# A Mamba-2 layer on one Trainium2 core: the scans of a block in two runs of two, with eight score slots

## The chip, the cores and the metric

The kernel runs on one core of a Trainium2 chip. The metric is the device time of one execution in microseconds (us), as the median of several executions. A kernel is made of five instruction streams that run beside each other and meet only at semaphores: TensorE (PE: matmuls, with its weight loads listed as PEld), VectorE (DVE), ScalarE (ACT), GpSimd (POOL) and SyncE (SP, which here only issues DMAs). Each stream is worked off strictly in its written order, so an instruction that waits holds up everything behind it on its own engine.

## What is computed

A Mamba-2 style mixer with 128 heads of 64 channels, 8 groups and a state of 128, on 4 sequences of 256 tokens with hidden size 512, then a gated feed-forward layer, each with a residual and a layer norm. Cut to what matters here:

```python
zxbcdt = hidden_states @ in_proj_w.T                 # gate | x | B | C | dt
xBC = silu(causal_conv(xBC, 4 taps) + conv_b)
xs = x * dt[..., None]
L  = exp(segment_sum(A * dt))                        # decay from token j to token i
Y  = (C B^T * L) @ xs  (+ the same across chunks)    # per head
y  = Y + D * x
y  = y * silu(gate)
y  = rms_norm per group of 1024 channels, * norm_w
out = y @ out_proj_w.T
x = layernorm(x + out);  x = layernorm(x + ffn(x))
```

The kernel computes the whole sequence of 256 tokens as one piece: per head and sequence, a 256x256 lower triangle of decayed scores times `xs`. That product is called a scan below.

## The kernel before

**Tiling.** The 8192 inner channels are worked off in 64 blocks `k` of 128 channels (two heads), 8 blocks to a group `g`, 8 groups. A block holds all 1024 tokens, in two halves `q` of 512 (two sequences each). Projections are split in two fp32r parts for precision: `w_hi`, `w_lo`, `x_hi`, `x_lo`, three products for each of four chunks of 128 of the hidden size.

**TensorE, per block** (`one`, L1104 ff., loops from L1154 on). There are four `unit`s of 12 matmuls of 512 columns (`project`, L1001): `unit(k+10, par, 0)` and `1` give the x half 0 and half 1 of the *next* block into PSUM banks `ip[0]` and `ip[1]`, `2` and `3` give its gate halves into the same two banks. There are four `scan`s, one for each sequence `b` (L1098): each multiplies `xs` by the decayed scores `m_sb`, two heads on two 64-column tiles of the array, into `yp`. There are two `turn`s (L1076): four transposes each of the next block's activated x into `tr`. The order is: unit 0, scan 0, unit 1, scan 1, unit 2, turn 0, scan 2, unit 3, turn 1, scan 3.

**ScalarE, per block.** `decay(k, b)` writes exp of the decay for both heads of sequence `b` into the two slots of `df` in PSUM (L512 with 256 columns, L514 with 128), each slot only after the score that used it two before is done. Besides: the first convolution tap `x_tap0` (L441), `x_tanh` (L446), `gate_tanh` (L487), the scaling of the output weights and their high part (L528, L536), and `split_hi`, the high part of the weights of block `k+2` (L423).

**VectorE, per block.** `score(k, b, h)` (L788) multiplies `df` by the group's scores `g_sb` into `m_sb`, which has four slots. `x_tap` (L691) adds taps 1 to 3 in place and, with the third, frees the bank `ip[q]` for TensorE. `x_silu` (L697), `gate` (L750, frees the bank again), `x_times_dt` (L757, reads `tr`, writes `xs`), `y_skip` (L795, adds `D*x` to a finished half of `yp`).

**GpSimd, per block.** The low parts `wo_lo` (L386) and `w_lo` (`split_lo`, L317, and the small L320), and `gated(k, q)` (L381), the product of y and gate.

**Group end** (`burst`): the output projection of the group's 1024 channels (L1148), eight token tiles, with the sum of squares: ACT squares (L560), DVE reduces (L841), PE sums over partitions (L1141).

**What sets the order.** Nothing but the written order in each stream and semaphores against counts. Each bank `ip[q]` is filled and emptied twice per block, so unit 2 waits for the third tap of half 0, unit 3 for the third tap of half 1, and the next block's units 0 and 1 for the two gates.

Of the kernel before, what the change touches and what calls it, by code (L numbers as in the profile page):

```python
# [49 lines left out]
def build(nc, hid_t, hid_n, dt_pack, bc_pack, in_pack, out_pack, gu_pack, down_pack, ffn_scale,  # L50
# [4 lines left out]
    with ExitStack() as ctx:  # L55
# [33 lines left out]
        m_sb = sb("m_sb", [P, 4, SC])  # L89
# [62 lines left out]
        block = ctx.enter_context(nc.Block())  # L152

        def group_loop(engine):

            return nc.Fori(0, NG - 1, engines=bass.OrderedEngineSet([engine.engine]), hint_back_edge=True)

# [150 lines left out]
        def _(pool):  # L308
# [86 lines left out]
            with group_loop(pool) as g:  # L395
                with pool.Fori(0, GB // 2) as pair:
                    for par in range(2):
                        one(g * GB + pair * 2 + par, par, pair * 2 + par, g)
                inverse_roots(g)
# [11 lines left out]
        def _(act):  # L411
# [112 lines left out]
            def one(k, par, kk, g, ahead=2, last=False):  # L524
                nxt = 1 - par
                decay(k, 0)
                act.wait_ge(wo_in[par], (k - par) * 8 + 16)
# [13 lines left out]
                decay(k, 2)  # L541
                if ahead == 2:
                    split_hi(k + 11, nxt)
                if ahead:
                    gate_tanh(k + 1, 0, nxt)
                decay(k, 3, heads=(0,))
                if ahead:
                    x_tanh(k + 1, 1, nxt)
                decay(k, 3, heads=(1,))
                if last:  # L550
                    y_hi(g, 0)
                if ahead:
                    gate_tanh(k + 1, 1, nxt)
                if last:
                    y_hi(g, 1)

            def burst(g, final=False):
                def square(t):
                    act.wait_ge(red_done, g * TT + (t + 1))
                    act.activation(sq[:, :, :], y_sb[:, :, t * P:(t + 1) * P], ACT.Square).then_inc(sq_done, 1)  # L560

                square(0)
# [3 lines left out]
                for t in range(TT):  # L566
                    if t + 1 < TT:
                        y_hi(g, 2 * t + 2)
                        square(t + 1)
# [90 lines left out]
        def _(dve):  # L660
# [120 lines left out]
            x_times_dt(0, 1, 0)  # L781

            def score(k, b, h):
# [14 lines left out]
            def one(k, par, g, ahead=True, last=False):  # L798
# [4 lines left out]
                for b in (1, 2):  # L803
                    if ahead:
                        x_tap(k + 1, b - 1, 1, nxt)
                        if b == 2:
                            x_silu(k + 1, 0, nxt)
                    score(k, b, 0)
                    if ahead:
                        x_tap(k + 1, b - 1, 2, nxt)  # L810
                    score(k, b, 1)
                    if ahead:
                        x_tap(k + 1, b - 1, 3, nxt)
                if ahead:
                    x_times_dt(k + 1, 0, nxt)
                score(k, 3, 0)
                dve.wait_ge(wo_in[par], (k - par) * 8 + 16)
                if last:
                    y_skip(k, 0, par)
                if ahead:  # L820
                    x_silu(k + 1, 1, nxt)
                score(k, 3, 1)
                if ahead:
                    gate(k + 1, 0, nxt)
                if not last:
                    y_skip(k, 0, par)
                    gate(k + 1, 1, nxt)
                    x_times_dt(k + 1, 1, nxt)
# [439 lines left out]
```

## Time and profile before

| | |
|---|---|
| median of 3 executions | 1769.61 us (1769.25 to 1770.24) |
| the profiled execution, its own time | 1771.14 us |
| its span, first to last instruction | 1769.3 us |
| PE busy | 1725.4 us, 98% of the span |
| DVE busy | 1313.5 us, 74% |
| ACT busy | 992.0 us, 56% |
| POOL busy | 540.4 us, 31% |
| mean granted TensorE clock | 0.995 of full speed |
| DMA | 159.58 MB, mean 90 GB/s |

The busy share of TensorE counts an instruction from its start to its modelled end, and matmuls overlap: one of 512 columns is listed as 0.40 us long, while the next one starts 0.23 us after it. What a matmul costs is therefore read from the distance between two starts, not from its length. VectorE and ScalarE instructions overlap by about 0.1 us in the same way.

### The profile page before, as it was taken

Reading aid. Unit: us, or ns where it says so; the run is one execution under the profiler, and the core shown is the slowest. Engines: PE = TensorE matmul, PEld = TensorE weight load, DVE = VectorE, ACT = ScalarE, POOL = GpSimd, SP = SyncE. Lnnn points to the kernel's source line nnn. Section 1 sums busy time; section 2 is a strip of 40 time slices with the busy share of each in tenths; the row PEclk is TensorE's granted clock in tenths of the full one; section 3 lists DMA queues with packets and bytes.
Section 4 is the critical chain, followed back from the end, with each engine's and each line's share of the span. In section 5 each row is a group of like instructions: output and inputs, shape, how many; then the busy total and the mean of one; then the engine's idle time right before and its main releaser. Section 6 shows DMA issues by size and latency. Waiting matters only on the chain.

```text
span 1769.3 us, 33348 instructions
## 1 busy us (share of the span) xinstructions
PE 1725.4 (98%) x8672; PEld 1307.2 (74%) x8672; DVE 1313.5 (74%) x2040; ACT 992.0 (56%) x1985; POOL 540.4 (31%) x460
## 2 busy tenths in 40 slices
PE   7798999999999999999999999999999999899998
PEld 5687777777777777777777777777777777688876
DVE  5987788688868886888688868886888678873235
ACT  5355676467646764675477547654765476532221
POOL 2544443144313431343134313431343134210000
PEclk9999999999999999999999999999999999999999
DMA  4125444054405440544054405440543054202100
GB/s 155 60 90 160 128 117 118 13 129 119 113 13 130 120 110 13 131 123 107 13 133 121 107 13 133 120 107 16 131 121 106 18 130 112 72 34 66 43 24 36
DMA packets 175551, 159.58 MB, mean 90 GB/s; under 512 B 68896, under 2 KB 151072, under 8 KB 175392
## 3 DMA queue, kind: packets, MB, share of 16 engines
q1 hardware_dynamic: 175520, 159.22, 34.2%
q8 instruction: 13, 0.21, 0.0%
q14 instruction: 18, 0.15, 0.0%
HBM read 150.23 MB, written 8.91 MB: 90 GB/s over the span
## 4 chain that ended last, share of the span: by engine, by line
PE 83%; issue 4%; ACT 1%; DVE 1%; POOL 1%; ACTq 0%; POOLq 0%; DVEq 0%
PE ip L1001 46%; PE ip L1148 20%; PE yp L1098 10%; PE ip L1205 3%; PE tr L1076 3%; DVE red L841 1%; POOL work L381 1%; PE yp L1141 1%; ACT df L514 0%; ACT df L512 0%; DVE work L750 0%; ACT work L487 0%; ACT yt_hi L522 0%; ACT wo_hi L536 0%; PE tr L1122 0%
## 5 line engine op out<-in xcount | busy, mean ns | idle before, releaser
L1001 PE MATMUL ip<-x_hi,w_hi 128*128 128x512 f32 x1264 | 527.8, 418 | 3.3 <-DVE xc L691 1.7
L1001 PE MATMUL ip<-x_hi,w_lo 128*128 128x512 f32 x1264 | 502.5, 398 | 0.0
L1001 PE MATMUL ip<-x_lo,w_hi 128*128 128x512 f32 x1264 | 500.3, 396 | 0.0
L691 DVE SCALAR_TENSOR_TENSOR xc<-ip,prm,xc 128x510 f32<-128x510 f32 (+2 forms) x432 | 319.7, 740 | 166.9 <-ACT xc L441 165.7
L1001 PEld LDWEIGHTS ip<-x_hi,w_hi 128*128 128x128 f32 x1264 | 237.8, 188 | 91.5 <-issue 43.8
L1001 PEld LDWEIGHTS ip<-x_hi,w_lo 128*128 128x128 f32 x1264 | 238.7, 189 | 56.6
L788 DVE SCALAR_TENSOR_TENSOR m_sb<-df,g_sb 128x384 f32<-128x384 f32 x512 | 276.4, 550 | 5.2 <-ACT df L514 2.6
L1001 PEld LDWEIGHTS ip<-x_lo,w_hi 128*128 128x128 f32 x1264 | 239.8, 190 | 47.1
L441 ACT ACTIVATE xc<-ip,prm 128x512 f32<-128x512 f32 x144 | 111.9, 777 | 237.2 <-PE ip L1001 224.2
L512 ACT ACTIVATE df<-cum_i,neg_cum_j 128x256 f32<-128x256 f32 x512 | 239.2, 467 | 7.2 <-issue 5.5
L381 POOL TENSOR_TENSOR work<-work 128x512 f32 (+1 forms) x128 | 170.1, 1329 | 220.2 <-DVE work L795 219.4
L1098 PE MATMUL yp<-m_sb,xs 128*64 128x256 f32 (+1 forms) x2048 | 223.0, 339 | 5.3 <-DVE m_sb L788 5.3
L317 POOL TENSOR_TENSOR w_lo<-w_raw,w_hi 128x1024 fp32r<-128x1024 f32 x71 | 157.4, 2216 | 230.6 <-ACT w_hi L423 230.6
L1148 PE MATMUL ip<-wo_hi,yt_hi 128*128 128x512 f32 x512 | 206.9, 412 | 0.8 <-ACT yt_hi L522 0.8
L1098 PEld LDWEIGHTS yp<-m_sb,xs 128*64 128x64 f32 x2048 | 124.4, 136 | 110.0 <-issue 70.1
L522 ACT CAST yt_hi<-work 128x512 fp32r<-128x512 f32 x128 | 79.3, 620 | 222.2 <-PE ip L1148 207.3
L1148 PE MATMUL ip<-wo_hi,yt_lo 128*128 128x512 f32 x512 | 200.1, 399 | 0.0
L1148 PE MATMUL ip<-wo_lo,yt_hi 128*128 128x512 f32 x512 | 199.8, 398 | 0.0
L514 ACT ACTIVATE df<-cum_i,neg_cum_j 128x128 f32<-128x128 f32 x512 | 182.9, 357 | 0.0
L386 POOL TENSOR_TENSOR wo_lo<-wo_raw,wo_hi 128x512 f32 (+1 forms) x64 | 76.2, 1191 | 240.1 <-ACT wo_hi L536 240.1
L841 DVE TENSOR_REDUCE red<-sq 128x128 f32<-128x1024 f32 x64 | 127.3, 1989 | 11.7 <-ACT sq L560 11.5
L487 ACT ACTIVATE work<-ip 128x512 f32<-128x512 f32 x128 | 76.3, 597 | 104.3 <-PE ip L1001 98.4
(113 smaller groups left out, 2082.3 us busy)
## 6 DMA issues: line engine op xcount, KB each, us to landing
w_raw<-in_pack SPq DMA_DIRECT2D x64, 514.5 KB, 3.6
wo_raw<-out_pack SPq DMA_DIRECT2D x64, 257.0 KB, 3.6
cum_i<-cum_scratch SPq DMA_DIRECT2D x128, 128.0 KB, 2.4
cum_i<-cum_scratch SPq DMA_DIRECT2D x128, 112.0 KB, 2.4
cum_i<-cum_scratch SPq DMA_DIRECT2D x128, 96.0 KB, 2.2
cum_i<-cum_scratch SPq DMA_DIRECT2D x128, 80.0 KB, 2.2
cum_i<-cum_scratch SPq DMA_DIRECT2D x128, 64.0 KB, 2.3
g_scratch<-work SPq DMA_DIRECT2D x8, 768.0 KB, 3.7
```

Source lines behind the costliest of these rows:

```text
L317: pool.tensor_tensor(r(w_lo[:, par, 0:cols]), w_raw[:, par, 0:cols], w_hi[:, par, 0:cols], ALU.subtract).then_inc(w_lo_done, 1)
L381: pool.tensor_tensor(y_sb[:, bass.ds(kk, 1), o], x_act[:, par, o].unsqueeze(1), g_act[:, par, o].unsqueeze(1), ALU.mult).then_inc(y_mul, 1)
L441: act.activation(xc[:, buf, :], bank, ACT.Identity, bias=prm[:, par, col + 4:col + 5], scale=prm[:, par, col + 3:col + 4]).then_inc(tap0_d ...
L512: act.activation(df[:, u % 2, 0:L], cum_i[:, b // 2, h, b % 2, 0:L], ACT.Exp, bias=neg_cum_j[:, 2 * b, head])
L514: act.activation(df[:, u % 2, L:SC], cum_i[:, b // 2, h, b % 2, L:SC], ACT.Exp, bias=neg_cum_j[:, 2 * b + 1, head]).then_inc(exp_done, 1)
L522: act.copy(r(yt_hi[:, c % 2, :, :]), y_sb[:, b0:b0 + 4, t * P:(t + 1) * P]).then_inc(yhi_done, 1)
L691: dve.scalar_tensor_tensor(o[:, :, s:], i[:, :, :L - s], prm[:, par, col + 3 - s:col + 4 - s], o[:, :, s:], ALU.mult, ALU.add).then_inc(co ...
L788: dve.scalar_tensor_tensor(m_sb[:, u % 4, :], df[:, u % 2, 0:SC], 1.0, g_sb[:, b, :], ALU.min, ALU.mult).then_inc(m_done, 1)
L841: dve.tensor_reduce(red[:, :], sq[:, :, :].rearrange("p k t -> p t k"), AX.X, ALU.add).then_inc(red_done, 1)
L1001: last = pe.matmul(bank, r(w[:, par, at:at + P]), r(x[:, c, q * HALF:(q + 1) * HALF]), start=(n == 0), stop=(n == 3 * KC - 1))
L1098: last = pe.matmul(yp[h * HD:(h + 1) * HD, q, o + j * P:o + L], xs[:, par, 2 * b + j, h * HD:(h + 1) * HD], m_sb[:, (2 * b + h) % 4, cols] ...
L1148: last = pe.matmul(ip[:, t % 2, :], r(y[:, c % 2, i, :]), r(w[:, b0 + i, :]), start=(c % 2 == 0 and (i, n) == (0, 0)), stop=(c % 2 == 1 an ...
```

## The change

`m_sb` gets eight slots in place of four, one for each sequence and head. TensorE's order in a block becomes: unit 0, unit 1, scan 0, scan 1, unit 2, turn 0, unit 3, turn 1, scan 2, scan 3. VectorE, ScalarE and GpSimd issue the same instructions as before in another order; `y_skip(k, 1)` and `x_times_dt(k, 1)` move from the end of a block into the next one, and a block's `y_skip` waits for the scans of its half counted with another offset. In a group's last block GpSimd multiplies half 0 before it splits weights, and ScalarE squares the first token tile before the last `gate_tanh`; after the last block VectorE reduces the squares ahead of the gate. Cut to its core:

```diff
-        m_sb = sb("m_sb", [P, 4, SC])
+        m_sb = sb("m_sb", [P, 8, SC])
# GpSimd
-            def one(k, par, kk, g, ahead=True):
+            def one(k, par, kk, g, ahead=True, last=False):
...
+                if last:
+                    gated(k, 0, par, kk, g)
                 if ahead:
                     split_lo(k + 11, 1 - par, 1024, 5)
-                gated(k, 0, par, kk, g)
+                if not last:
+                    gated(k, 0, par, kk, g)
                 gated(k, 1, par, kk, g)
# ScalarE
                 decay(k, 0)
+                decay(k, 1)
...
                 if ahead:
                     act.wait_ge(prm_done, k + 11)
                     x_tap0(k + 1, 0, nxt)
-                decay(k, 1)
...
+                decay(k, 2)
                 if ahead:
                     act.wait_ge(y_mul, k * 2 + 1)
                     x_tap0(k + 1, 1, nxt)
                     x_tanh(k + 1, 0, nxt)
-                decay(k, 2)
                 if ahead == 2:
                     split_hi(k + 11, nxt)
-                if ahead:
-                    gate_tanh(k + 1, 0, nxt)
-                decay(k, 3, heads=(0,))
+                decay(k, 3)
                 if ahead:
                     x_tanh(k + 1, 1, nxt)
-                decay(k, 3, heads=(1,))
+                    gate_tanh(k + 1, 0, nxt)
                 if last:
                     y_hi(g, 0)
+                    y_hi(g, 1)
+                    square(g, 0)
                 if ahead:
                     gate_tanh(k + 1, 1, nxt)
-                if last:
-                    y_hi(g, 1)
# VectorE
-                dve.scalar_tensor_tensor(m_sb[:, u % 4, :], df[:, u % 2, 0:SC], 1.0, g_sb[:, b, :],
+                dve.scalar_tensor_tensor(m_sb[:, u, :], df[:, u % 2, 0:SC], 1.0, g_sb[:, b, :],
-                dve.wait_ge(diag_done, k * 4 + (2 * q + 4))
+                dve.wait_ge(diag_done, k * 4 + (2 * q + 6))
+            def one(k, par, g, ahead=True, first=False, last=False):
                 nxt = 1 - par
                 dve.wait_ge(g_in, g * 16 + 16)
                 score(k, 0, 0)
                 score(k, 0, 1)
+                if not first:
+                    y_skip(k - 1, 1, nxt)
+                score(k, 1, 0)
+                score(k, 1, 1)
+                x_times_dt(k, 1, par)
+                if ahead:
+                    x_tap(k + 1, 0, 1, nxt)
+                    x_tap(k + 1, 0, 2, nxt)
+                    x_tap(k + 1, 0, 3, nxt)
+                score(k, 2, 0)
+                score(k, 2, 1)
+                if ahead:
+                    x_tap(k + 1, 1, 1, nxt)
+                    x_silu(k + 1, 0, nxt)
+                    x_tap(k + 1, 1, 2, nxt)
                 score(k, 3, 0)
+                if ahead:
+                    x_tap(k + 1, 1, 3, nxt)
                 dve.wait_ge(wo_in[par], (k - par) * 8 + 16)
+                y_skip(k, 0, par)
                 if ahead:
                     x_silu(k + 1, 1, nxt)
+                    x_times_dt(k + 1, 0, nxt)
+                    gate(k + 1, 0, nxt)
                 score(k, 3, 1)
                 if not last:
                     gate(k + 1, 1, nxt)
...
                 rest(0)
                 rest(1)
+                sum_squares(0)
                 if not final:
                     gate(g * GB + GB, 1, 0)
-                sum_squares(0)
-                if not final:
-                    x_times_dt(g * GB + GB, 1, 0)
                 y_skip(g * GB + (GB - 1), 1, 1)
# TensorE
             def one(k, par, g, ahead=True):
+                for j in range(2):
+                    pe.wait_ge(out_free, g * TT + (j + 1))
+                    if ahead:
+                        unit(k + 10, par, j)
                 pe.wait_ge(ms_done, g * TT + 1)
-                for b in range(BATCH):
-                    if b < 2:
-                        pe.wait_ge(out_free, g * TT + (b + 1))
-                    if b > 0:
-                        scan(k, b - 1, par)
-                    if ahead:
-                        unit(k + 10, par, b)
-                        if b >= 2:
-                            turn(k + 1, b - 2, 1 - par)
-                scan(k, BATCH - 1, par)
+                scan(k, 0, par)
+                scan(k, 1, par)
+                if ahead:
+                    for q in range(2):
+                        unit(k + 10, par, 2 + q)
+                        turn(k + 1, q, 1 - par)
+                scan(k, 2, par)
+                scan(k, 3, par)
```

## Rows read from the trace of the kernel before

**Rows 1.** Page, part 1: busy time, share of the span, instructions, per engine.

```profile
PE 1725.4 (98%) x8672; PEld 1307.2 (74%) x8672; DVE 1313.5 (74%) x2040; ACT 992.0 (56%) x1985; POOL 540.4 (31%) x460
```

**Rows 2.** PE's waits: line waited for, us in total, times, longest.

```profile
PE yp L1141 <- DVE red L841: 5.6, 7, 0.8
PE yp L1098 <- DVE m_sb L788: 5.3, 4, 2.5
```

**Rows 3.** Timeline of PE, a steady block: start, us, operation, count.

```profile
612.89 0.60 PE L1076 MATMUL tr<-ident,work 128*128 128x128 f32 x4
613.41 0.87 PE L1098 MATMUL yp<-m_sb,xs 128*64 128x256 f32 x8
614.22 0.50 PE L1001 MATMUL ip<-x_hi,w_hi 128*128 128x512 f32 x1
614.55 0.40 PE L1001 MATMUL ip<-x_lo,w_hi 128*128 128x512 f32 x1
...
616.90 0.40 PE L1001 MATMUL ip<-x_hi,w_lo 128*128 128x512 f32 x1
617.23 0.87 PE L1098 MATMUL yp<-m_sb,xs 128*64 128x256 f32 x8
...
629.50 0.87 PE L1098 MATMUL yp<-m_sb,xs 128*64 128x256 f32 x8
```

**Rows 4.** The same scan as at 613.41, from its second pair on.

```profile
613.68 0.60 PE L1098 MATMUL yp<-m_sb,xs 128*64 128x256 f32 x6
```

**Rows 5.** Timeline of PE in the last burst: a turn with matmuls behind it.

```profile
1562.32 0.60 PE L1122 MATMUL tr<-ident,acc 128*128 128x128 f32 x4
1562.67 0.48 PE L1148 MATMUL ip<-wo_hi,yt_hi 128*128 128x512 f32 x1
1562.99 0.39 PE L1148 MATMUL ip<-wo_lo,yt_hi 128*128 128x512 f32 x1
```

**Rows 6.** Timeline of ACT, a steady block; in brackets idle time and what ended it.

```profile
617.42 0.78 ACT L441 ACTIVATE xc<-ip,prm 128x512 f32<-128x512 f32 x1 [1.75 <-PE ip L1001]
618.10 0.47 ACT L512 ACTIVATE df<-cum_i,neg_cum_j 128x256 f32<-128x256 f32 x1
...
618.79 0.46 ACT L512 ACTIVATE df<-cum_i,neg_cum_j 128x256 f32<-128x256 f32 x1
...
623.80 1.04 ACT L423 CAST w_hi<-w_raw 128x1024 fp32r<-128x1024 f32 x1
```

**Rows 7.** Timeline of DVE; the first row from the start of the kernel.

```profile
41.70 1.52 DVE L691 SCALAR_TENSOR_TENSOR xc<-ip,prm,xc 128x508 f32<-128x508 f32 x2
...
614.92 0.74 DVE L795 SCALAR_TENSOR_TENSOR work<-work,wo_raw,yp 128x512 f32<-128x512 f32 x1
...
618.23 0.75 DVE L691 SCALAR_TENSOR_TENSOR xc<-ip,prm,xc 128x510 f32<-128x510 f32 x1 [1.64 <-ACT xc L441]
618.90 0.55 DVE L788 SCALAR_TENSOR_TENSOR m_sb<-df,g_sb 128x384 f32<-128x384 f32 x1
619.36 0.74 DVE L691 SCALAR_TENSOR_TENSOR xc<-ip,prm,xc 128x508 f32<-128x508 f32 x1
...
622.70 0.68 DVE L697 SCALAR_TENSOR_TENSOR work<-work,xc 128x512 f32<-128x512 f32 x1
623.30 0.55 DVE L788 SCALAR_TENSOR_TENSOR m_sb<-df,g_sb 128x384 f32<-128x384 f32 x1
```

**Rows 8.** Timeline of POOL and DVE where a silu meets a GpSimd operation.

```profile
53.84 2.34 POOL L317 TENSOR_TENSOR w_lo<-w_raw,w_hi 128x1024 fp32r<-128x1024 f32 x1
54.34 2.38 DVE L697 SCALAR_TENSOR_TENSOR work<-work,xc 128x512 f32<-128x512 f32 x1
...
613.69 1.28 POOL L381 TENSOR_TENSOR work<-work 128x512 f32 x1 [1.82 <-DVE work L795]
```

**Rows 9.** Timeline, first block of a group: PE's first matmul, DVE's first scores.

```profile
694.36 0.39 PE L1001 MATMUL ip<-x_hi,w_hi 128*128 128x512 f32 x1
...
695.59 1.02 DVE L788 SCALAR_TENSOR_TENSOR m_sb<-df,g_sb 128x384 f32<-128x384 f32 x2 [0.28 <-issue]
```

More of the change, by code:

```diff
@@ L150, in late_down @@
             return x_hi[:, n - LATE, 0:HID], x_lo[:, n - LATE, 0:HID]
-        block = ctx.enter_context(nc.Block())
         def group_loop(engine):
             return nc.Fori(0, NG - 1, engines=bass.OrderedEngineSet([engine.engine]), hint_back_edge=True)
+        block = ctx.enter_context(nc.Block())
         def r(ap):
@@ L395, in _ @@
             with group_loop(pool) as g:
-                with pool.Fori(0, GB // 2) as pair:
+                with pool.Fori(0, GB // 2 - 1) as pair:
                     for par in range(2):
                         one(g * GB + pair * 2 + par, par, pair * 2 + par, g)
+                one(g * GB + (GB - 2), 0, GB - 2, g)
+                one(g * GB + (GB - 1), 1, GB - 1, g, last=True)
                 inverse_roots(g)
@@ L540, in one, with square @@
                     x_tanh(k + 1, 0, nxt)
-                decay(k, 2)
                 if ahead == 2:
                     split_hi(k + 11, nxt)
-                if ahead:
-                    gate_tanh(k + 1, 0, nxt)
-                decay(k, 3, heads=(0,))
+                decay(k, 3)
                 if ahead:
                     x_tanh(k + 1, 1, nxt)
-                decay(k, 3, heads=(1,))
+                    gate_tanh(k + 1, 0, nxt)
                 if last:
                     y_hi(g, 0)
+                    y_hi(g, 1)
+                    square(g, 0)
                 if ahead:
                     gate_tanh(k + 1, 1, nxt)
-                if last:
-                    y_hi(g, 1)
+            def square(g, t):
+                act.wait_ge(red_done, g * TT + (t + 1))
+                act.activation(sq[:, :, :], y_sb[:, :, t * P:(t + 1) * P], ACT.Square).then_inc(sq_done, 1)
             def burst(g, final=False):
[L558 to L562, printed above, removed]
                 if final:
@@ L568, in burst @@
                         y_hi(g, 2 * t + 2)
-                        square(t + 1)
+                        square(g, t + 1)
                         y_hi(g, 2 * t + 3)
@@ L780, in _ @@
             x_times_dt(0, 0, 0)
-            x_times_dt(0, 1, 0)
             def score(k, b, h):
@@ L802, in one @@
                 score(k, 0, 1)
-                for b in (1, 2):
-                    if ahead:
[L805 to L813, printed above, removed]
-                if ahead:
-                    x_times_dt(k + 1, 0, nxt)
+                if not first:
[3 more added lines that the diff above has]
+                x_times_dt(k, 1, par)
+                if ahead:
+                    x_tap(k + 1, 0, 1, nxt)
[7 more added lines that the diff above has]
+                    x_tap(k + 1, 1, 2, nxt)
                 score(k, 3, 0)
+                if ahead:
+                    x_tap(k + 1, 1, 3, nxt)
                 dve.wait_ge(wo_in[par], (k - par) * 8 + 16)
-                if last:
-                    y_skip(k, 0, par)
+                y_skip(k, 0, par)
                 if ahead:
                     x_silu(k + 1, 1, nxt)
+                    x_times_dt(k + 1, 0, nxt)
+                    gate(k + 1, 0, nxt)
                 score(k, 3, 1)
-                if ahead:
-                    gate(k + 1, 0, nxt)
                 if not last:
-                    y_skip(k, 0, par)
                     gate(k + 1, 1, nxt)
-                    x_times_dt(k + 1, 1, nxt)
-                    y_skip(k, 1, par)
             def burst(g, final=False):
@@ L903, in _ @@
             with group_loop(dve) as g:
+                one(g * GB, 0, g, first=True)
                 with dve.Fori(0, GB // 2 - 1) as pair:
-                    for par in range(2):
-                        one(g * GB + pair * 2 + par, par, g)
-                one(g * GB + (GB - 2), 0, g)
+                    for i in range(2):
+                        one(g * GB + pair * 2 + (1 + i), 1 - i, g)
                 one(g * GB + (GB - 1), 1, g, last=True)
                 burst(g)
+            one(NBLK - GB, 0, NG - 1, first=True)
             with dve.Fori(0, GB // 2 - 1) as pair:
-                for par in range(2):
-                    one(pair * 2 + ((NG - 1) * GB + par), par, NG - 1)
-            one(NBLK - 2, 0, NG - 1)
+                for i in range(2):
+                    one(pair * 2 + ((NG - 1) * GB + 1 + i), 1 - i, NG - 1)
             one(NBLK - 1, 1, NG - 1, ahead=False, last=True)
@@ L988, in _ @@
         def _(pe):
-            pe.sem_inc(diag_done, 2)
+            pe.sem_inc(diag_done, 4)
             pe.sem_inc(out_done, FIRST)
@@ L1099, in scan @@
                                          xs[:, par, 2 * b + j, h * HD:(h + 1) * HD],
-                                         m_sb[:, (2 * b + h) % 4, cols], start=(j == 0), stop=(j == 1),
+                                         m_sb[:, 2 * b + h, cols], start=(j == 0), stop=(j == 1),
                                          skip_group_check=True)
```

2 lines of the change are left out of this document (removed).

## The prediction, made before the changed kernel was run

> **What bounds the kernel now.** I read the page's busy shares first, then TensorE's waits, then one steady block on TensorE, and only then the other engines beside it. TensorE is busy 98% of the span, the next engine 74% [rows 1]. Inside the seven groups that loop, its only listed wait is for the sum of squares, seven times 0.8 us, 5.6 us in all; another 5.3 us lie before the four scans of the very last block, which has no projections to hide behind [rows 2]. So in 63 of 64 blocks TensorE waits for nobody, and only fewer or tighter TensorE slots can shorten them. The question is whether its 16.09 us per block (613.41 to 629.50) are all work. They are not [rows 3]. Matmuls of 512 columns start 0.235 us apart (ten intervals from 614.55 to 616.90). But a scan starts 0.33 us after the last of them (616.90 to 617.23), 0.10 more; the first matmul after a scan takes 0.33 (614.22 to 614.55), again 0.10 more. A turn of four transposes is listed with 0.60, its last transpose with 0.27, so they start 0.11 apart and should take 0.44 in all; the scan starts 0.52 after the turn, 0.08 to 0.09 more. A scan takes 0.81 up to the unit behind it. Its first pair (two heads, side by side) takes 0.27 until 613.68; the rest is listed to 614.28, its last pair starts 0.27 before that, at 614.01, and 0.21 pass until the unit [rows 4]. Between second and last pair lie 0.33, one pair of 256 columns (0.22) and one of 128 (0.11). Bare work is thus 2 x 0.22 + 2 x 0.11 = 0.65: 0.05 to 0.06 too much at the first pair, 0.10 after the last. Around each scan I count 0.09 + 0.055 + 0.10 + 0.10 = 0.345 us that is no work. Check: 48 x 0.235 + 2 x 0.44 + 4 x 0.65 + 4 x 0.345 = 16.14, against 16.09.
>
> **Part 1: two borders per block less.** The change sets four lone scans into two pairs, so two entries and two exits go: 2 x 0.345 = 0.69 us per block. It adds two seams that the trace doesn't show: scan behind scan, and turn 0 directly before unit 3. The second has near kin: in the last burst a turn at 1562.32 has its next matmul at 1562.67 and the one after at 1562.99 [rows 5]; 0.67 less one interval of 0.235 is 0.435, the bare turn. That seam costs 0.00. For scan behind scan the nearest rows are pair behind pair in a scan, at no extra cost [rows 4], and a scan entered from something else, 0.09 + 0.055 = 0.145. Both sides of the new seam have the same 64-column form, with nothing different between them but a semaphore that has long been reached, so I take 0.00 and keep 0.145 as the bound, 2 x 63 x 0.145 = 18 us. It can't be below nothing, as 0.65 are already bare intervals. The gain: 63 x 0.69 = 43.5 us.
>
> The rows show the extra time wherever 64-column and 128-column matmuls meet, and none between turn and unit, though there data and line change too [rows 3, 5]. The Trainium skill says of this (TensorEngine Tiling (Array Packing), Key Properties) that changing the tiling mode drains the engine and changing only the tile does not. The trace agrees with its 0.2 us on either side of a scan; by that rule the seam between scans is free and the sum stays 43.5, by the other bound it would be 25.
>
> **Part 2: can the others keep up with 15.4 us?** VectorE and ScalarE issue the same instructions. I lay one block out from unit 0's first matmul at 0. TensorE: unit 1 at 2.9, scans at 5.8 and 6.5, unit 2 at 7.3, turn 10.2, unit 3 at 10.5, turn 13.4, scans 13.9 and 14.6, next block 15.4. ScalarE starts 0.52 after a unit's last matmul (616.90 to 617.42), so tap 0 of half 0 starts at 0.33 + 10 x 0.235 + 0.52 = 3.2 and that of half 1 at 6.0; it lasts 0.78, and VectorE follows 0.03 later (618.23) [rows 6, 7]. The tight chain is the one that empties both banks. VectorE's three taps of half 0 now stand one behind the other, each needing the one before. Such a pair is listed with 1.52, of which the second is 0.74, so 0.78 apart, where a tap before a score takes 0.67; 0.1 more for each of two. They start at 4.0, 4.8 and 5.6; the third ends at 6.3, before unit 2 at 7.3. Then (score 0.46, silu 0.60 [rows 7]): scores 6.2 and 6.7, tap 7.15 (its tap 0 ended at 6.8), silu 7.8, tap 8.4, score 9.1, tap 9.55 to 10.3. Unit 3 wants to start at 10.5: 0.2 to spare, the smallest margin of the walk, kept by nothing else. The score at 9.1 needs an exp that follows on ScalarE tap 0 at 6.0 (0.68 to the next, 617.42 to 618.10), tanh (0.5) and the weights' high part at 7.2 (1.04 listed, 0.95 to the next); two exps take 0.69 per head (618.10 to 618.79) [rows 6]; from 8.15 it is done at 8.9. All else has over 1 us. y_skip 0 at 10.2 (0.66) is followed by silu, x_times_dt and gate (0.6 each) and a score to 13.2, and scan 3 needs it at 14.6. The gate of half 1 waits for unit 3's tanh and ends at 15.0. The moved y_skip and x_times_dt stand with four scores between -0.4 and 2.9, ahead of the tap at 4.0, and unit 1 needs that gate only at 2.9. GpSimd's product for the moved y_skip ends near 2.8 (1.3 us [rows 8]), before ScalarE's wait for it at 6.0. On SyncE the load of output weights now waits for that y_skip too, 2 us later in the block, with the next decay rows behind it; they are needed 12 us later. m_sb's eight slots only take waits away. Steady blocks: no stall.
>
> **Part 3: ends of groups.** In a group's last block GpSimd's product of half 0 no longer stands behind the split, so y_hi and the first square are done near 14.3, not after the burst began; VectorE reduces before the gate. The reduced squares are due one chunk (2.9 us) after 15.4 and come near 17.2, even if VectorE's first difference waits out a GpSimd operation. So the 5.6 us of [rows 2] go; what is then late is nothing, as the next squares have had over 2 us. A group's first block is worse off. Its first score starts 1.2 us after the first matmul (694.36 to 695.59 [rows 9]), not 0.4 before it. ScalarE, which now has both decays ahead of tap 0, must follow two scores: exps to 3.2, then the weights' scaling (0.6), so tap 0 starts at 3.8 and not 3.2. The chain ends at 10.9, unit 3 is 0.5 late, in eight blocks: 4 us given back (0 to 8). The last block I leave at its 5.3 us of waits: y_skip and x_times_dt enter it, while its scores can begin sooner (1 us either way).
>
> **Sum.** -43.5 - 5.6 + 4 = -45 us. The profiled execution of 1771.14 us (span 1769.3 and 1.8 around it) would become 1726; it lay 1.5 above the median, so the median goes from 1769.6 to 1724.5. My own range for this case is 1716 (first blocks lose nothing, the last block gains) to 1733.
>
> **The rivals.** (a) *A seam or the tap chain costs.* Either scan behind scan costs its bound, 18 us, or the chain ends more than 0.2 us late and unit 3 waits. Being 0.4 late on it costs 0.2 in each of 63 blocks, 13 us. Against: the rows on both sides; for: the 0.2 margin is smaller than any in the kernel before. Time 1733 to 1745. (b) *Slower: silu falls behind GpSimd.* At 53.84 GpSimd began a split of 2.34 us; VectorE's silu, which reads two SBUF operands, began at 54.34 and is listed with 2.38 where it takes 0.68 elsewhere [rows 7, 8]. It ended 0.54 after GpSimd. In the new order silu of half 0 starts at 7.8 and the split starts when ScalarE's high part is done, 7.2 + 1.04 = 8.3. VectorE is 0.5 ahead. If it arrives later than that, silu ends at 8.3 + 2.0 + 0.54 = 10.8, the two taps and a score behind it at 12.6, and unit 3 is 2.1 us late in every block: -0.69 + 2.1 = +1.4, times 63 is 89 us, less the 5.6: about 1855. It needs only half a microsecond on VectorE. The Trainium skill names the same conflict (GPSIMD Engine Reference, Specifications): SBUF interfaces shared with VectorE when an instruction there has two SBUF inputs; the trace agrees, 2.38 us against 0.68. Silu of half 1, at 10.9, meets the product on GpSimd (1.3 us) almost to the tenth; if it loses, it ends at 12.8 and the chain behind it at 14.5, just before 14.6, at no cost. (c) *It doesn't do what it says*: the 0.345 belong to each scan and not to the border, so only the ends of groups move: 1768 to 1772.
>
> **How the numbers follow.** Forecast 0.67, (a) 0.20, (b) 0.07, (c) 0.06. The likeliest gives 1724.5. The range takes the forecast's own bounds and nearly all of (a): 1716 to 1743, leaving about 0.15 outside. A difference of 0.2%, 3.5 us, is about what a measurement of this kernel can tell from none. Faster: forecast, (a) and a third of (c), 0.89; same 0.04; slower 0.07.
>
> **What would show it.** In the changed profile the second scan of a run starts 0.7 after the first and its first pair takes 0.22, not 0.27; a block takes 15.4 us; TensorE's list of waits has none on L691, or only eight of about 0.5; that on L841 is gone; silu (L697) of half 0 stays at 0.68 us. A period of 15.7 would speak for the seam, waits on L691 for the chain, and a silu of 2 us or more for (b). If scans keep 0.81 us each, part 1 is wrong.

## The result and the profile after

The changed kernel takes 1723.66 us (1723.11 to 1724.46) beside 1769.86 us for the kernel before on the same chip, a ratio of 0.974 with a 95% interval of 0.9725 to 0.9754: 46.2 us less, forecast were 45. The profiled execution spans 1721.3 us, 48.0 less than the one of before; what the other 1.8 us are is told with the sum below.

The first view is the page of the changed kernel: its span and busy times, and the group of the scans in part 5 (the lines moved: L1000 is the unit, L1097 the scan, L1075 the turn, L693 the tap, L699 the silu, L789 the score, L842 the reduction, L1142 the sum over partitions, L1149 the output projection).

```profile
span 1721.3 us, 33238 instructions
PE 1683.4 (98%) x8672; PEld 1310.6 (76%) x8672; DVE 1328.6 (77%) x2040; ACT 993.8 (58%) x1985; POOL 549.8 (32%) x460
...
L1097 PE MATMUL yp<-m_sb,xs 128*64 128x256 f32 (+1 forms) x2048 | 196.5, 334 | 3.7 <-DVE m_sb L789 3.7
```

Instructions are the same number on every engine as in [rows 1], TensorE's busy share is 98% before and after, and yet 42 us of its busy time are gone. In the steady blocks that is the whole of the change: TensorE had no waits there to lose, its own slots became tighter.

The timeline of TensorE in one steady block, start, length, operation and count, shows where:

```profile
579.47 1.52 PE L1097 MATMUL yp<-m_sb,xs 128*64 128x256 f32 x16
580.92 0.50 PE L1000 MATMUL ip<-x_hi,w_hi 128*128 128x512 f32 x1
...
586.73 1.52 PE L1097 MATMUL yp<-m_sb,xs 128*64 128x256 f32 x16
588.18 0.50 PE L1000 MATMUL ip<-x_hi,w_hi 128*128 128x512 f32 x1
...
591.09 0.60 PE L1075 MATMUL tr<-ident,work 128*128 128x128 f32 x4
591.45 0.48 PE L1000 MATMUL ip<-x_hi,w_hi 128*128 128x512 f32 x1
591.76 0.39 PE L1000 MATMUL ip<-x_lo,w_hi 128*128 128x512 f32 x1
...
594.85 1.52 PE L1097 MATMUL yp<-m_sb,xs 128*64 128x256 f32 x16
```

Two scans take 1.45 us up to the next unit (579.47 to 580.92), where two lone ones took 2 x 0.81 = 1.62 [rows 3, 4]. Outside these times a lone scan costs another 0.19 us (before its first pair, and in the first matmul behind it), and that too is paid once less. 579.47 to 594.85 is a block: 15.38 us against 16.09. A turn is followed by a unit 0.36 us after its start, as in [rows 5]. Within a pair of scans nothing marks the border between them: the second scan starts 0.70 us after the first and 0.11 after the last pair in front of it, the distance that the 128-column pairs of one scan have among themselves.

TensorE's waits in the changed kernel, in total, times, longest:

```profile
...
PE yp L1097 <- DVE m_sb L789: 3.7, 4, 1.8
PE ip L1000 <- DVE xc L693: 2.9, 3, 1.7
...
PE tr L1075 <- DVE work L699: 0.7, 1, 0.7
```

The seven waits for the reduced squares [rows 2] are gone from the list, and there is a new one for a silu. The last block's waits for scores are 3.7 us where they were 5.3. Of the three waits for the taps, the longest (1.7) lies ahead of the first group and is in the kernel before as well, and 1.04 belong to one late block, told of below. The wait that was forecast for a group's first block isn't in this list: it stands on the weight load ahead of unit 3's first matmul, 0.36 to 0.40 us in each of the six groups between the first and the last.

The other engines' walk through a block can be laid beside the one in the prediction. Unit 0 starts at 580.92. DVE, ACT and POOL in that block:

```profile
584.12 0.78 ACT L446 ACTIVATE xc<-ip,prm 128x512 f32<-128x512 f32 x1 [0.69 <-PE ip L1000]
584.94 2.31 DVE L693 SCALAR_TENSOR_TENSOR xc<-ip,prm,xc 128x510 f32<-128x510 f32 x3 [0.96 <-ACT xc L446]
...
587.16 1.01 DVE L789 SCALAR_TENSOR_TENSOR m_sb<-df,g_sb 128x384 f32<-128x384 f32 x2
...
588.09 0.74 DVE L693 SCALAR_TENSOR_TENSOR xc<-ip,prm,xc 128x510 f32<-128x510 f32 x1
588.12 1.03 ACT L428 CAST w_hi<-w_raw 128x1024 fp32r<-128x1024 f32 x1
588.75 0.68 DVE L699 SCALAR_TENSOR_TENSOR work<-work,xc 128x512 f32<-128x512 f32 x1
...
589.24 2.47 POOL L317 TENSOR_TENSOR w_lo<-w_raw,w_hi 128x1024 fp32r<-128x1024 f32 x1 [2.52 <-ACT w_hi L428]
...
590.47 0.73 DVE L693 SCALAR_TENSOR_TENSOR xc<-ip,prm,xc 128x506 f32<-128x506 f32 x1
...
591.90 0.69 DVE L699 SCALAR_TENSOR_TENSOR work<-work,xc 128x512 f32<-128x512 f32 x1
592.04 1.71 POOL L381 TENSOR_TENSOR work<-work 128x512 f32 x1
```

Counted from 580.92: tap 0 at 3.2 (forecast 3.2), the three taps from 4.0 (4.0), the scores at 6.2 (6.2), tap 1 of half 1 at 7.2 (7.15), the silu at 7.8 (7.8), GpSimd's split at 8.3 (8.3), the chain's last tap at 9.55 (9.55), done at 10.3, and unit 3 at 591.45, that is 10.5 (10.5). The margin of 0.2 us holds. The last two rows are silu of half 1 and GpSimd's product, which met "almost to the tenth" in the prediction: the silu came first by 0.14 us and took its usual 0.69.

### The profile page after: what moved, and what is told of

The parts are those of the page before. It is cut to its first block, busy times and chain, and to the rows that moved or that the text cites. A ratio compares the mean times of both kernels' runs of the same rounds, so it can differ in the third digit from the quotient of the medians.

```text
span 1721.3 us, 33238 instructions
## 1 busy us (share of the span) xinstructions
PE 1683.4 (98%) x8672; PEld 1310.6 (76%) x8672; DVE 1328.6 (77%) x2040; ACT 993.8 (58%) x1985; POOL 549.8 (32%) x460
## 4 chain that ended last, share of the span: by engine, by line
PE 84%; DVE 3%; issue 2%; ACT 1%; DVEq 0%; POOL 0%; ACTq 0%; POOLq 0%
PE ip L1000 46%; PE ip L1149 21%; PE yp L1097 10%; PE ip L1206 3%; PE tr L1075 3%; DVE xc L693 1%; DVE m_sb L789 1%; PE yp L1142 1%; ACT wo_raw L534 0%; ACT xc L446 0%; ACT df L519 0%; PE tr L1123 0%; ACT df L517 0%; DVE red L842 0%; DVEq L788 0%
## 5 line engine op out<-in xcount | busy, mean ns | idle before, releaser
L1000 PE MATMUL ip<-x_hi,w_hi 128*128 128x512 f32 x1264 | 519.6, 411 | 5.1 <-DVE xc L693 2.9
L1000 PE MATMUL ip<-x_hi,w_lo 128*128 128x512 f32 x1264 | 500.7, 396 | 0.0
L1000 PE MATMUL ip<-x_lo,w_hi 128*128 128x512 f32 x1264 | 499.7, 395 | 0.0
L693 DVE SCALAR_TENSOR_TENSOR xc<-ip,prm,xc 128x510 f32<-128x510 f32 (+2 forms) x432 | 320.2, 741 | 72.1 <-ACT xc L446 65.0
L381 POOL TENSOR_TENSOR work<-work 128x512 f32 (+1 forms) x128 | 197.1, 1540 | 331.8 <-DVE work L796 329.5
L1000 PEld LDWEIGHTS ip<-x_hi,w_hi 128*128 128x128 f32 x1264 | 237.6, 188 | 77.0 <-issue 22.2
L789 DVE SCALAR_TENSOR_TENSOR m_sb<-df,g_sb 128x384 f32<-128x384 f32 x512 | 271.3, 550 | 19.2 <-ACT df L519 11.9
L1000 PEld LDWEIGHTS ip<-x_hi,w_lo 128*128 128x128 f32 x1264 | 238.1, 188 | 57.7
L1000 PEld LDWEIGHTS ip<-x_lo,w_hi 128*128 128x128 f32 x1264 | 238.5, 189 | 49.3
L317 POOL TENSOR_TENSOR w_lo<-w_raw,w_hi 128x1024 fp32r<-128x1024 f32 x71 | 162.6, 2290 | 149.4 <-ACT w_hi L428 149.4
L1149 PE MATMUL ip<-wo_hi,yt_hi 128*128 128x512 f32 x512 | 206.8, 412 | 0.9 <-DVE yt_lo L836 0.7
L1097 PE MATMUL yp<-m_sb,xs 128*64 128x256 f32 (+1 forms) x2048 | 196.5, 334 | 3.7 <-DVE m_sb L789 3.7
L1149 PE MATMUL ip<-wo_lo,yt_hi 128*128 128x512 f32 x512 | 199.4, 397 | 0.0
L1149 PE MATMUL ip<-wo_hi,yt_lo 128*128 128x512 f32 x512 | 199.2, 397 | 0.0
L1097 PEld LDWEIGHTS yp<-m_sb,xs 128*64 128x64 f32 x2048 | 127.5, 137 | 75.8 <-issue 37.5
L842 DVE TENSOR_REDUCE red<-sq 128x128 f32<-128x1024 f32 x64 | 127.5, 1992 | 11.7 <-ACT sq L562 11.5
L451 ACT ACTIVATE work<-xc 128x512 f32<-128x512 f32 x160 | 100.0, 625 | 55.2 <-DVE xc L693 55.0
```

The costliest lines, as they stand in the source:

```text
L317: pool.tensor_tensor(r(w_lo[:, par, 0:cols]), w_raw[:, par, 0:cols], w_hi[:, par, 0:cols], ALU.subtract).then_inc(w_lo_done, 1)
L381: pool.tensor_tensor(y_sb[:, bass.ds(kk, 1), o], x_act[:, par, o].unsqueeze(1), g_act[:, par, o].unsqueeze(1), ALU.mult).then_inc(y_mul, 1)
L451: act.activation(dst, xc[:, buf, :], ACT.Tanh).then_inc(tanh_done, 1)
L693: dve.scalar_tensor_tensor(o[:, :, s:], i[:, :, :L - s], prm[:, par, col + 3 - s:col + 4 - s], o[:, :, s:], ALU.mult, ALU.add).then_inc(co ...
L789: dve.scalar_tensor_tensor(m_sb[:, u, :], df[:, u % 2, 0:SC], 1.0, g_sb[:, b, :], ALU.min, ALU.mult).then_inc(m_done, 1)
L842: dve.tensor_reduce(red[:, :], sq[:, :, :].rearrange("p k t -> p t k"), AX.X, ALU.add).then_inc(red_done, 1)
```

## The experiments

The ratios are to the kernel before on the same chip. It took 1769.61 to 1769.86 us on every chip used here, so that times of different runs can be set against each other to a few tenths of a us.

**Is it the border or the scan?** The first run puts turn 1 between the two scans of the second run.

```diff
-                    for q in range(2):
-                        unit(k + 10, par, 2 + q)
-                        turn(k + 1, q, 1 - par)
+                    unit(k + 10, par, 2)
+                    turn(k + 1, 0, 1 - par)
+                    unit(k + 10, par, 3)
                 scan(k, 2, par)
+                if ahead:
+                    turn(k + 1, 1, 1 - par)
                 scan(k, 3, par)
```

> The changed kernel with turn 1 put between scan 2 and scan 3 (TensorE's order only). Theory: the lost time lies at every border between 64-column and 128-column matmuls, so one run of two scans becomes two lone scans again and costs 0.345 us in each of 63 blocks, 22 us: about 1745 us, block period 15.73. Somewhat less (1740) if transposes hide their weight load behind a scan. Rival: the extra time belongs to each scan as such, or to a run of scans standing behind a turn; then nothing changes, 1724 us.

Measured: 1741.48 us (1740.67 to 1742.59), ratio 0.9843 (0.9827 to 0.9860); 18 us more than the changed kernel, with the same instructions on every engine and all other orders unchanged. TensorE's timeline of that kernel:

```profile
592.78 1.52 PE L1097 MATMUL yp<-m_sb,xs 128*64 128x256 f32 x16
...
600.47 0.87 PE L1097 MATMUL yp<-m_sb,xs 128*64 128x256 f32 x8
601.27 0.66 PE L1075 MATMUL tr<-ident,work 128*128 128x128 f32 x4
601.86 0.87 PE L1097 MATMUL yp<-m_sb,xs 128*64 128x256 f32 x8
...
608.47 1.52 PE L1097 MATMUL yp<-m_sb,xs 128*64 128x256 f32 x16
```

592.78 to 608.47 is 15.69, so 0.30 per block. The scan before the turn is back at 0.80, and the turn behind a scan is listed with 0.66 in place of 0.60: 0.06 more, and not the 0.10 of a matmul of 512 columns. In the timeline of weight loads the turn's first load behind the scan starts together with its transpose (601.27), where behind a unit it starts 0.23 us ahead of it. That is the lower of the two ends expected. A lone scan's price is its borders.

**What makes the border?** In the kernel before, the scans were given the full width of the array, both heads' columns at once. The second head's product then overwrites the first's: the kernel leaves out half of the scans' result.

```diff
-                        last = pe.matmul(yp[h * HD:(h + 1) * HD, q, o + j * P:o + L],
-                                         xs[:, par, 2 * b + j, h * HD:(h + 1) * HD],
+                        last = pe.matmul(yp[:, q, o + j * P:o + L],
+                                         xs[:, par, 2 * b + j, :],
```

> The kernel before, with each scan matmul reading all 128 columns of xs and writing all 128 partitions of yp (64-column tiles are gone; the second head's product overwrites the first's, so the result of the scans is another one). The two heads can no longer run side by side, so a bare scan takes 1.30 us in place of 0.65. Theory: the borders come from the change of column form; they vanish with it, and the block period is 16.08 + 4 x (0.65 - 0.345) = 17.3 us, about 1847 us in all. Rival: they come from the change between fp32 and fp32r, or of the PSUM bank; then they stay, period 18.7 us and about 1935 us.

Measured: 1844.68 us (two executions, 1843.96 and 1845.40), ratio 1.0424. TensorE's timeline of that kernel:

```profile
615.14 0.60 PE L1076 MATMUL tr<-ident,work 128*128 128x128 f32 x4
615.57 1.47 PE L1098 MATMUL yp<-m_sb,xs 128*128 128x256 f32 x8
616.80 0.48 PE L1001 MATMUL ip<-x_hi,w_hi 128*128 128x512 f32 x1
...
624.01 0.39 PE L1001 MATMUL ip<-x_hi,w_lo 128*128 128x512 f32 x1
```

The scan now starts 0.43 us after the turn, not 0.52 [rows 3]. It takes 1.23 up to the unit, plus 0.32 to that unit's second matmul (617.12) less the usual 0.235, so 1.3 us, which is its bare work. The next scan starts at 624.25, 0.24 after the last matmul of the unit in front of it, where it took 0.33. All parts of the border have vanished, though data type (fp32 against fp32r), bank and source still change there, and the block takes 17.33 us for the 17.3 expected. It is the change between 64-column and 128-column matmuls that costs. The edit takes away two things at once, the narrow form and that two heads run side by side; which of them makes the border isn't parted by these runs. The Trainium skill (TensorEngine Tiling (Array Packing), Key Properties) says that changing the tiling mode drains TensorE; these rows agree, with 0.345 us around a lone scan in the 64-column form and none at full width.

**What were the other engines' orders for?** The kernel before with eight slots and TensorE's new order alone. The diff is TensorE's part and the slots of the change, nothing else.

```diff
+                for j in range(2):
+                    pe.wait_ge(out_free, g * TT + (j + 1))
+                    if ahead:
+                        unit(k + 10, par, j)
...
+                scan(k, 0, par)
+                scan(k, 1, par)
...
```

> The kernel before with eight slots and TensorE's new order alone; ScalarE, VectorE and GpSimd keep their old orders. Theory: the borders go (-43.5 us) but the old order interleaves exps and scores of sequence 1 with the taps, so the chain of half 1's third tap ends about 0.2 to 0.3 us after unit 3 could start, and the wait for the squares (5.6 us in all) stays: 1735 to 1750 us, waits of TensorE on the taps (L691) in every block. Rival: the other engines' orders matter little, 1729 us, without such waits.

Measured: 1741.43 us (1741.23 and 1741.64), ratio 0.9841, within the range expected. The place where it loses is in the timeline of TensorE's weight loads:

```profile
597.47 0.19 PEld L1001 LDWEIGHTS ip<-x_hi,w_hi 128*128 128x128 f32 x1 [0.21 <-DVE xc L691]
```

and in TensorE's waits:

```profile
PE yp L1143 <- DVE red L841: 6.0, 7, 0.9
```

Its blocks take 15.61 to 15.65 us, 0.24 over the changed kernel: 15 us in 63 blocks. The wait for the third tap does not show among the matmuls' waits, as I had expected it to, but on the weight load ahead of unit 3's first matmul, 0.21 us. The squares' wait of the group end is kept in full (6.0 us). TensorE's order alone thus brings 28 of the 46 us. Of the other 18, 15 are the tap chain; the rest is the group end, less what the new orders lose in a group's first block.

**Four slots.** The changed kernel, slots and the waits that guard them as before.

```diff
-        m_sb = sb("m_sb", [P, 8, SC])
+        m_sb = sb("m_sb", [P, 4, SC])
...
-                dve.scalar_tensor_tensor(m_sb[:, u, :], df[:, u % 2, 0:SC], 1.0, g_sb[:, b, :],
+                dve.scalar_tensor_tensor(m_sb[:, u % 4, :], df[:, u % 2, 0:SC], 1.0, g_sb[:, b, :],
...
-            pe.sem_inc(diag_done, 4)
+            pe.sem_inc(diag_done, 2)
...
```

> The changed kernel with four slots for the scores as before. The scores of sequence 2 must then wait until scan 0 is done, at about 6.9 us of the block in place of 6.2, 0.65 us later. Theory: the silu of half 0 then starts at 8.45 us, after GpSimd's split (8.3 us) has begun, is held until that ends, and unit 3 is some 2.2 us late in every block: 1840 to 1860 us, silu (L699) listed with over 2 us. Rival: silu isn't held, only the 0.65 us less the margin of 0.2 count: about 1753 us. Second rival: the slots don't matter, 1724 us.

Measured: 1867.69 us (1865.92 and 1869.46), ratio 1.0554 (1.0533 to 1.0575): 144 us slower than with eight slots, and slower than the kernel before. Timeline of a block of that kernel:

```profile
580.24 1.02 DVE L789 SCALAR_TENSOR_TENSOR m_sb<-df,g_sb 128x384 f32<-128x384 f32 x2 [0.50 <-PE yp L1097]
...
581.73 2.00 POOL L317 TENSOR_TENSOR w_lo<-w_raw,w_hi 128x1024 fp32r<-128x1024 f32 x1 [2.34 <-ACT w_hi L428]
581.83 2.44 DVE L699 SCALAR_TENSOR_TENSOR work<-work,xc 128x512 f32<-128x512 f32 x1
...
584.40 0.65 PE L1075 MATMUL tr<-ident,work 128*128 128x128 f32 x4 [0.65 <-DVE work L699]
...
586.10 0.50 PE L1000 MATMUL ip<-x_hi,w_hi 128*128 128x512 f32 x1 [1.05 <-DVE xc L693]
```

The two scores wait 0.50 us for scan 0. The silu starts 0.10 after GpSimd's split has begun (581.83 and 581.73) and is listed with 2.44 us; it ends 0.54 after the split. TensorE then waits twice. This is the prediction's rival (b), brought on by a wait of half a microsecond. It doesn't come in every block, as had been expected, but in 46: in a group's first block the silu is 0.24 us ahead of the split, in its last GpSimd's product stands ahead of the split, and at the very end there are no weights left to split. The time beyond the expected range has rows of its own, the matmuls behind the second wait:

```profile
586.66 0.40 PE L1000 MATMUL ip<-x_hi,w_lo 128*128 128x512 f32 x1
586.89 0.59 PE L1000 MATMUL ip<-x_hi,w_hi 128*128 128x512 f32 x1
587.28 0.63 PE L1000 MATMUL ip<-x_lo,w_hi 128*128 128x512 f32 x1
```

From 587.28 on they start 0.43 us apart and not 0.235, some 3.4 us long: the granted clock from 587 to 590 us is 0.50, the lower of TensorE's two clocks (1.2 in place of 2.4 GHz), after it had been idle for 0.65 and 1.05 us close together. Such a block takes 19.1 or 19.5 us where others of this kernel take 17.6 or 18.0. The trace has seventeen such stretches in the groups, about 26 us at 1.5 each; without them the kernel would lie near 1842 us, inside the range. The mean granted clock is 0.979, in the changed kernel it is 0.996.

**The hold alone.** The changed kernel with the silu one place later on VectorE, and the same with, besides, GpSimd's product ahead of its split (the second diff):

```diff
                     x_tap(k + 1, 1, 1, nxt)
-                    x_silu(k + 1, 0, nxt)
                     x_tap(k + 1, 1, 2, nxt)
+                    x_silu(k + 1, 0, nxt)
```

```diff
-                if last:
-                    gated(k, 0, par, kk, g)
+                gated(k, 0, par, kk, g)
                 if ahead:
                     split_lo(k + 11, 1 - par, 1024, 5)
-                if not last:
-                    gated(k, 0, par, kk, g)
```

> The changed kernel with VectorE's silu of half 0 one place later, behind tap 2 of half 1. It then would start at about 8.55 us of a block in place of 7.8, after GpSimd's split has begun at 8.3. Theory: it is held until the split ends at 10.3 and ends near 10.85 (listed with 2.3 us), the score and tap behind it end at 12.0, unit 3 is 1.5 us late in each of 63 blocks: about 1818 us. Rival: VectorE and GpSimd don't hinder each other here; the order costs at most 0.1 us for a tap right behind the one it needs: 1724 to 1728 us.

> As silu_late, but GpSimd does the product of half 0 ahead of the split in every block, so that the split runs from 12.3 to 14.3 us, away from both silus. Theory: the hold is gone and with it nearly all of the loss, 1722 to 1728 us, silu at 0.68 us. If silu_late lost its time to the order on VectorE and not to GpSimd, this kernel loses the same.

Measured: 1815.99 us (1815.60 and 1816.38), ratio 1.0258, and 1726.22 us (1725.99 and 1726.45), ratio 0.9751. In the first:

```profile
588.58 2.39 POOL L317 TENSOR_TENSOR w_lo<-w_raw,w_hi 128x1024 fp32r<-128x1024 f32 x1 [2.53 <-ACT w_hi L428]
588.87 2.64 DVE L699 SCALAR_TENSOR_TENSOR work<-work,xc 128x512 f32<-128x512 f32 x1
```

In the second the silu in the same place on VectorE, with no split beside it:

```profile
590.88 0.68 DVE L696 SCALAR_TENSOR_TENSOR work<-work,xc 128x512 f32<-128x512 f32 x1
```

One place on VectorE costs 92 us with the split beside it and 3.0 without (1726.22 beside 1723.18 us, the kernel pool_first below: GpSimd's product ahead, the silu in its old place). VectorE's order is the same in both, so it is the meeting with GpSimd that is paid for. The silu has both operands in SBUF. The taps, which have one of them in PSUM, keep 0.74 and 0.73 us beside the same split (589.35 and 590.47 in the changed kernel). That silu_late came out within 2 us of the 1818 expected is in part luck: the hold costs 1.54 and 1.93 us by turns in 54 blocks, and not 1.5 in 63. The Trainium skill (GPSIMD Engine Reference, Specifications) says that GpSimd shares its SBUF interfaces with VectorE and that there is contention with instructions there that have two SBUF inputs. These rows agree, and the price is theirs: the whole rest of GpSimd's instruction and 0.55 us.

**Four slots without the hold.** The four-slot kernel with GpSimd's product ahead of its split (both diffs above).

> Four slots, with GpSimd's product ahead of the split. Takes the hold out of the four-slot kernel and leaves the slots' own cost: the scores of sequence 2 start 0.65 us later, less the margin of 0.2, plus up to 0.1 for the exposed weight load: 0.45 to 0.55 us per block, 1750 to 1758 us, with TensorE waiting for the taps (L693). If it stays near the four-slot kernel's time, the hold was not the cause there.

Measured: 1750.51 us (1749.99 and 1751.04), ratio 0.9888 (0.9870 to 0.9906), within the range expected. The list of waits has 12.6 us for the taps (L690 in that kernel) in 63 places, 1.7 of them ahead of the first group and 1.04 in the one late block, so some 0.16 in nearly every block. Block periods are 15.8 and 15.9. So of the 144 us that four slots cost, 117 are the hold and what follows from it (the clock among it), 27 the slots themselves.

**Is there a better version?** First the changed kernel with GpSimd's product ahead of the split in every block (pool_first), measured apart. Then three kernels beside each other: the changed one again, that one again, and the latter with ScalarE's order altered in a group's first block.

```diff
+                if first:
+                    act.wait_ge(prm_done, k + 11)
+                    x_tap0(k + 1, 0, nxt)
                 act.wait_ge(wo_in[par], (k - par) * 8 + 16)
                 act.activation(wo_raw[:, par, 0:HID], wo_raw[:, par, 0:HID], ACT.Copy,
                                scale=wo_raw[:, par, HID:HID + 1]).then_inc(wo_scaled, 1)
...
                 decay(k, 3)
+                if first:
+                    act.wait_ge(wo_scaled, k + 1)
+                    act.wait_ge(out_done, g * TT + 1)
+                    act.copy(r(wo_hi[:, bass.ds(kk, 1), :]), wo_raw[:, par, 0:HID].unsqueeze(1)).then_inc(wo_hi_done, 1)
```

> The changed kernel with GpSimd's product of half 0 ahead of the split in every block, VectorE's order unchanged. Theory: steady blocks stay at 15.39 us; the one late block of the profiled execution (17.58 us, where a gap in VectorE's issue let the silu fall behind the split) loses at most the gap itself: 1721 to 1722.5 us, a gain of 1 to 2 us. Rival: the late split delays weights or output products somewhere: slower than 1724 us.

> The changed kernel once more, on the same chip and in the same rounds as the two below: 1723 to 1725 us, and again one block of the last group with a gap of about 1.5 us in VectorE's issue and a period of some 17.5 us.

> GpSimd's product ahead of its split in every block, beside the changed kernel in the same rounds. The late block's silu isn't held, so it ends 0.5 to 0.8 us sooner, less than one execution differs from the next: ratio to the changed kernel 0.9995, no difference that can be measured.

> As pool_first_again, and in the first block of each of the seven looped groups ScalarE does tap 0 of half 0 ahead of the scaling of the output weights, and their high part only after the last exps. Theory: the chain in that block then starts at 3.2 us and not 3.8, unit 3 is no longer 0.4 us late, 7 x 0.4 = 2.7 us less than pool_first_again: about 1720.5 us. Rival: another wait of the first block comes next (VectorE's first scores start 1.2 us late anyway): 1722 to 1723 us.

Measured, in this order: 1723.18 us (1721.59 to 1724.05), where I had expected at most 1722.5, then 1724.48 (1722.96 to 1725.74), 1722.59 (1722.52 to 1723.51) and 1721.41 us (1720.88 to 1722.69). Against the kernel before the last three are 0.9742, 0.9735 and 0.9727, each with an interval of about 0.0013 to either side, so the intervals overlap and none is shown to be faster than another by time alone. In the traces the first block does what it should by two thirds. Its turn and unit 3, in the changed kernel and in the last one:

```profile
684.23 0.60 PE L1075 MATMUL tr<-ident,work 128*128 128x128 f32 x4
684.96 0.50 PE L1000 MATMUL ip<-x_hi,w_hi 128*128 128x512 f32 x1
```

```profile
684.01 0.60 PE L1080 MATMUL tr<-ident,work 128*128 128x128 f32 x4
684.49 0.50 PE L1005 MATMUL ip<-x_hi,w_hi 128*128 128x512 f32 x1
```

Where nothing waits, the unit starts 0.36 after the turn. It is 0.37 late in the changed kernel, 0.12 in the other: 0.25 us in each of six blocks, 1.5 us and not the 2.7 expected. In the first group's block the two traces can't be compared, as TensorE's clock differs there (see the sum below).

## Why the prediction was right, and where it was off

**The borders (part 1).** 0.69 us per block, 43.5 in all. Measured 16.08 less 15.39, the same 0.69, in every block but a group's first and the one told of below. Both unseen seams cost what I took for them, nothing: scan behind scan 0.11 us from pair to pair, turn before unit 0.36. Rival (c) falls with the full-width kernel, the bound of 18 us for the seam with the timeline above.

**The walk (part 2).** Right to 0.1 us in all eight places that I checked, and its smallest margins are the ones that decide: 0.2 us before unit 3, and the 0.5 us between the silu (7.8) and GpSimd's split (8.3), measured 0.49. In a group's first block only 0.26 are left of it, as tap 0 comes late there: that margin the prediction didn't look at, and that it held was luck. That the split is the dangerous neighbour I put into rival (b) with 7%; in the steady blocks it did not happen, but once it did. Rival (b)'s own price was a rough one: it took the hold for all 63 blocks, and the runs that brought it on had it in 54 and 46. In the last group VectorE had a gap with nothing to wait for, and fell behind the split:

```profile
1395.29 2.00 POOL L317 TENSOR_TENSOR w_lo<-w_raw,w_hi 128x1024 fp32r<-128x1024 f32 x1 [2.33 <-ACT w_hi L428]
...
1395.71 0.75 DVE L693 SCALAR_TENSOR_TENSOR xc<-ip,prm,xc 128x510 f32<-128x510 f32 x1 [1.48 <-issue]
...
1396.37 1.46 DVE L699 SCALAR_TENSOR_TENSOR work<-work,xc 128x512 f32<-128x512 f32 x1
```

```profile
1397.96 0.65 PE L1075 MATMUL tr<-ident,work 128*128 128x128 f32 x4 [0.65 <-DVE work L699]
1399.66 0.51 PE L1000 MATMUL ip<-x_hi,w_hi 128*128 128x512 f32 x1 [1.04 <-DVE xc L693]
```

That block took 17.58 us, 2.2 more than its neighbours; the prediction's steady blocks had no such block. In the profile of the kernel run again the gap was 1.73 us and the block took 19.2, with the clock at 0.66 in the 5 us behind the wait. With GpSimd's product ahead of the split the gap (1.55 us) stayed, but the silu behind it took 0.68 and the block 16.9. Of the 2.2 us, about 1.5 are thus the gap's and 0.7 the hold's. Why VectorE pauses there is open; it is the third block of the last group, whose code is a copy of its own, and I did not try another layout.

**The group end (part 3).** The wait for the squares is gone, worth 0.89 us per burst (48.14 to 47.25 from the first matmul of a burst to its last), 6.2 us for the 5.6 of the list. But the term "come near 17.2" was mis-sized by 1 us. VectorE's two differences are listed with 2.81 together, as the first one is held by GpSimd's split (624.49 to 626.88, itself late because the product before it took 1.82 us beside a silu), and the reduction ends at 629.93, when the sum over partitions was due at 630.0:

```profile
625.22 2.81 DVE L836 TENSOR_TENSOR yt_lo<-work,yt_hi 128x512 fp32r<-128x512 f32 x2 [0.19 <-ACT yt_hi L527]
...
627.95 1.98 DVE L842 TENSOR_REDUCE red<-sq 128x128 f32<-128x1024 f32 x1
...
630.05 0.38 PE L1142 MATMUL yp<-ones,red 128*128 128x1 f32 x2
```

That is 18.25 of the block's own time and not 17.2; it came in time by less than 0.1 us.

**First and last blocks.** Unit 3 of a group's first block was to be 0.5 us late, it is 0.37: 3 us given back for the 4 forecast. The last block, left at no change within 1 us, waits 3.7 us for scores in place of 5.3, but not all of these 1.6 us arrive: from turn 0 of the block before it (1507.57 and 1460.88) to the end of the span are 261.8 and 260.4 us, 1.35 less, and 0.35 of these are a border.

**The sum** by these parts: -43.5 - 6.2 + 3.0 - 1.0 = -47.7, plus 1.9 for the one late block (2.2, of which 0.3 were there before) is -45.8, against -46.2 by the medians. The two profiled executions, from which the parts are read, lie 48.0 apart, and 1.5 of the rest is TensorE's clock at the start of the first group. In the profiled execution of the kernel before, the first eight matmuls of the first unit start 0.43 us apart (granted clock 0.83 from 160 to 165 us), in that of the changed kernel 0.235 (1.00); but in the changed kernel run again they start 0.43 apart as well (0.76). So this differs from one execution to the next and isn't the change's. The forecast of -45 was right to 1.2 us; its misses of 0.6, 1.0, 1.0 and 1.9 us went both ways, and that they all but cancel is luck.

## What to carry to other kernels

Where one engine is busy 98% of the time, look at the distance between its instructions at each change of kind, not at its waits: a few matmuls in 64-column form cost 0.35 us of borders however few they are, so gather them into runs. The orders of the other engines decide whether that gain arrives, so lay one block out from the rows and look for the smallest margins; here a margin of half a microsecond separated 1724 us from 1868. And give a VectorE instruction with two operands in SBUF a place where no GpSimd instruction is about to start.

## What the runs showed of the hardware

- The hold goes by who starts first. The silu began 0.49 us ahead of the split (in a group's first block 0.26) and took 0.68 us; it began 0.10 behind it and took 2.44. However late it comes, it ends 0.54 or 0.55 us after GpSimd's instruction, so that a silu 1.09 us behind took 1.46. If GpSimd comes second, it is GpSimd that is listed with more: 1.71 us for a product of 1.29 that meets a silu 0.14 us old.
- A wait of TensorE can cost twice. In the four-slot kernel two idle stretches of 0.65 (or 1.04) and 1.05 us, 1.7 us apart, were followed in some blocks by some 3.4 us at the lower clock, another 1.5 us; in others, with the same waits, not.
- Behind a 64-column scan, a turn of four 128-column transposes is listed with 0.06 us more (0.66 in place of 0.60), and the first 512-column matmul takes 0.10 more (0.33 in place of 0.235).
